# Null key added by heads: one row of weights instead of a product per group, in a cross-attention and feed-forward kernel

## The chip, the cores and the metric

The kernel runs on the 8 cores of one Trainium2 chip, one batch element on each. No core talks to another; all weights are loaded by every core. The time is that of the slowest core in device microseconds, the median of several executions.

## The reference, cut to what matters

Per batch element: 56 query rows of width 128 and 1500 context rows of width 128; 16 heads of width 64. A null key and a null value, the same for all heads, are put ahead of the context.

```python
x = stable_layernorm(x, g_in)
q = x @ Wq                                   # 56 x 1024
kv = context @ Wkv
k, v = jnp.split(kv, 2, axis=-1)
k = jnp.concatenate([nk, k], axis=2)         # nk = null_kv[0], for every head
v = jnp.concatenate([nv, v], axis=2)         # nv = null_kv[1], for every head
sim = jnp.einsum('bhid,bhjd->bhij', q * SCALE, k)
attn = jax.nn.softmax(sim, axis=-1)
out = jnp.einsum('bhij,bhjd->bhid', attn, v)
out = out.transpose(0, 2, 1, 3).reshape(b, n, HEADS * DIM_HEAD) @ Wo
return stable_layernorm(out, g_out)
```

The result is added to x, normalised, and goes through a feed-forward layer with weights rounded to -1, 0, 1 and activations rounded to 8 bits.

## The kernel before

The 16 heads times 56 queries make 896 rows, cut into 7 tiles of 128 rows. For each tile t, TensorE makes the scores against all 1500 context rows and the null key (score_tile), VectorE finds the row maxima, ScalarE takes the exponentials with row sums (exp). Each probability is kept as two float16 parts, a high one (ScalarE, VectorE) and a low one (GpSimd, VectorE). DMA transposes on SP's queue, three for each of tiles 0 to 5, one after another, bring them into pT; tile 6 is turned on TensorE. Then context_sum multiplies the turned probabilities with the raw context, 36 products of 128x128 for a tile, and VectorE's drain_attn(t) scales the sum into attnT with the reciprocals of the row sums. The value weights come after that: values_of(g) multiplies attnT by wv head by head, ScalarE copies the result (copy_values), and project(g) multiplies it by Wo and adds into one bank, output. This is done in four groups of tiles, GROUPS; READY says how many heads are complete after each (4, 9, 13, 16), and whole pairs of heads go through project.

Reciprocals are spread over partitions by spread_sums(t): inv_rows, the reciprocals repeated along 128 columns, is transposed into the bank side, and beside it one column with the null key's probability (null_prob, by GpSimd) becomes a row. ScalarE copies both (copy_spread: spread and null_row). values_of starts each group with products of the null value with null_row, one for the even and one for the odd heads, before the heads are added to them.

Each engine runs a list written out by hand, and semaphores join them. What sets the order around the change, on TensorE: score_tile(4), the last bank of context_sum(0), spread_sums(1), context_sum(1), score_tile(5), spread_sums(2), context_sum(2), score_tile(6), spread_sums(3), context_sum(3), values_of(0), turning tile 6, spread_sums(4), context_sum(4), weight_total, values_of(1), project(0), spread_sums(5), context_sum(5), values_of(2), spread_sums(6), context_sum(6), project(1), values_of(3), project(2), project(3). context_sum(1) to context_sum(5) wait for the drain of the tile before (attn_drained), as they share a bank. project(0) waits for weights_mean, which VectorE makes behind drain_attn(4). After project(3) VectorE's chain of the norms and the feed-forward layer follows.

Of the kernel before, what the change touches and what calls it, by code (L numbers as in the profile page):

```python
# [14 lines left out]
P = 128  # L15
N, D = 56, 128
# [23 lines left out]

PROBS = 3
# [14 lines left out]
READY = [0] + [t1 * P // N for _, t1 in GROUPS]  # L56
# [17 lines left out]
def build(nc, a, out):  # L74

    with ExitStack() as stack:
# [21 lines left out]
        wo = sb("wo", [P, PAIRS, D])  # L98
        null_value = sb("null_value", [1, DH])
# [44 lines left out]
        null_row = sb("null_row", [1, ROWS])  # L144
# [42 lines left out]
        null_value_loaded = sem("null_value_loaded")  # L187
# [47 lines left out]
        null_row_ready = sem("null_row_ready")  # L235
# [75 lines left out]
        values_bank = scores[:, 4, 0:PAIRS * N].rearrange("p (k n) -> p k n", n=N)  # L311
# [11 lines left out]
        def _(sp):  # L323
# [22 lines left out]
            sp.dma_start(wo[:], a["wo"]).then_inc(wo_loaded, 16)  # L346
            sp.dma_start(ffn[:], a["ffn"]).then_inc(ffn_loaded, 16)
            sp.dma_start(null_value[:], a["null_value"]).then_inc(null_value_loaded, 16)
            sp.dma_start(gout[0:N, :], a["gout"]).then_inc(gout_loaded, 16)
            for t in range(TILES):  # L350
                if t not in TURNED:
                    for b in range(BANKS):
                        transposed(t, b)

# [75 lines left out]
        def _(act):  # L430
# [58 lines left out]
            def copy_spread(t):  # L489
                act.wait_ge(inv_spread, t + 1)  # L490
                if t >= 2:
                    act.wait_ge(attn_drained, t - 1)
                nc.scalar.copy(spread[:, t % 2, :], side[:, 0:P]).then_inc(spread_copied, 1)  # L493
                nc.scalar.copy(null_row[0:1, rows_of(t)], side[0:1, P:2 * P]).then_inc(null_row_ready, 1)

            def copy_values(g):
                pairs = slice(pairs_ready[g], pairs_ready[g + 1])
                act.wait_ge(values_filled, g + 1)
                nc.scalar.copy(values[:, pairs, :], values_bank[:, pairs, :]).then_inc(values_ready, 1)
# [21 lines left out]
            for t in range(2, TILES - 1):  # L521
# [3 lines left out]
                copy_spread(t - 2)  # L525
            exp(TILES - 1, 0)
# [9 lines left out]
            copy_spread(5)  # L536
            copy_values(1)
# [318 lines left out]
        def _(pe):  # L856
# [61 lines left out]
            def spread_sums(t):  # L918

                if t > 0:  # L920
                    pe.wait_ge(spread_copied, t)
                    pe.wait_ge(null_row_ready, t)
# [50 lines left out]
            def values_of(g):  # L973
                if g == 0:
                    pe.wait_ge(wv_loaded, 16)
                    pe.wait_ge(null_value_loaded, 16)

                    pe.wait_ge(exp_done, exps(5, 1))
                else:
                    pe.wait_ge(values_ready, g)  # L980
                h0, h1 = READY[g], READY[g + 1]
                pe.wait_ge(null_row_ready, GROUPS[g][1])
                pairs = [((h0 + 1 - e) // 2, (h1 + 1 - e) // 2) for e in range(2)]
                for e, (p0, p1) in enumerate(pairs):
                    nulls = null_row[:].rearrange("a (p e n) -> a e p n", e=2, n=N)[:, e, p0:p1, :]
                    nc.tensor.matmul(values_bank[half[e], p0:p1, :], null_value[:], nulls, start=True, stop=False)
                pe.wait_ge(attn_drained, GROUPS[g][1])
                for e, (p0, p1) in enumerate(pairs):
                    for p in range(p0, p1):
                        h = 2 * p + e  # L990
                        last = nc.tensor.matmul(values_bank[half[e], p, :], wv[:, h, :],  # L991
                                                attnT[:, h * N:(h + 1) * N], start=False, stop=(p == p1 - 1))
                last.then_inc(values_filled, 1)

            def project(g):
                if g == 0:
                    pe.wait_ge(wo_loaded, 16)

                    pe.wait_ge(weights_mean, 1)
                pe.wait_ge(values_ready, g + 1)  # L1000
# [32 lines left out]
            score_tile(4)  # L1033
            context_sum(0, (2,))
# [18 lines left out]
            values_of(2)  # L1053
            spread_sums(6)
            context_sum(6)
            project(1)
# [71 lines left out]
```

## Time and profile before

| | |
|---|---|
| median of 3 runs | 76.58 us (76.24 to 76.7) |
| profiled execution, its own time | 76.45 us |
| its spans by core | 72.8 to 74.9 us |
| page: span | 74.8 us |
| TensorE matmul busy | 62.2 us, 83% |
| VectorE, ScalarE, GpSimd busy | 47.5, 34.1, 26.3 us |

The page shows one core. A span is the time from a core's first to its last instruction. PEclk is the granted clock of TensorE in tenths of 2.4 GHz, in 40 slices of 1.87 us. Busy matmuls overlap, so the chain of waits, not the busy share, tells what ended last.

### The profile page before, as it was taken

The page shows a single profiled execution, that of the slowest core. Times are in us where ns is not written, and L with a number is a line of the kernel's source. Part 1 is how long each engine was busy: PE and PEld are TensorE (multiplying, and loading weights), DVE is VectorE, ACT ScalarE, POOL GpSimd, SP SyncE. Part 2 cuts the span into 40 slices and gives each one's busy share as a digit, 9 for nine tenths or more (in the row PEclk, how much of TensorE's full clock was granted, in tenths as well). Part 3 has the DMA queues.
Part 4 walks back from the last instruction along what each step waited for, and adds up shares of the span by engine and source line. Part 5 has one row for each costly group of instructions (what it writes and reads, how often), then busy time and mean ns, then how long its engine had stood idle before and what let it go on. Part 6 is the DMA issues. An engine that isn't in the chain of part 4 may idle for free.

```text
span 74.8 us, 1887 instructions; the slowest of 8 cores (72.8 to 74.9 us)
## 1 busy us (share of the span) xinstructions
PE 62.2 (83%) x558; PEld 51.1 (68%) x558; DVE 47.5 (63%) x122; ACT 34.1 (46%) x75; POOL 26.3 (35%) x40
## 2 busy tenths in 40 slices
PE   2998889994999879809999999699998999929630
PEld 1764667893878778609989898579897868717410
DVE  0341654889783999998957878757201168776730
ACT  3400442926997197078972584976112054004010
POOL 3330000029209709754793356810596002020000
PEclk9999999999857999995699999999999999999999
DMA  0778998998129961997969999799100000000000
GB/s 0 177 165 275 347 261 316 213 334 330 29 47 191 182 119 40 189 203 145 87 136 204 182 194 193 142 193 76 28 13 0 0 0 0 0 0 0 0 9 15
DMA packets 20525, 9.41 MB, mean 126 GB/s; under 512 B 19196, under 2 KB 19364, under 8 KB 20516
## 3 DMA queue, kind: packets, MB, share of 16 engines
q1 hardware_dynamic: 20516, 9.30, 60.4%
q8 instruction: 5, 0.08, 0.6%
q14 instruction: 4, 0.03, 0.1%
HBM read 4.55 MB, written 0.03 MB: 61 GB/s over the span
## 4 chain that ended last, share of the span: by engine, by line
PE 52%; DVE 27%; issue 12%; ACT 4%; DVEq 1%; ACTq 0%
DVE part_neg L619 10%; PE attn L859 7%; PE scores L899 5%; PE attn L966 4%; PE attn L968 4%; PE attn L967 4%; PE scores L900 4%; PE scores L901 4%; PE scores L1002 2%; DVE ctx_parts L613 2%; PE scores L991 2%; PE scores L914 2%; PE side L882 2%; PE attn L882 2%; PE scores L868 1%
## 5 line engine op out<-in xcount | busy, mean ns | idle before, releaser
L389 POOL TENSOR_TENSOR halves<-probs,halves 128x512 f16<-128x512 f32 x11 | 14.2, 1288 | 12.9 <-DVE halves L650 10.6
L966 PE MATMUL attn<-pT,ctx_parts 128*128 128x128 f16 x72 | 13.9, 232 | 2.9 <-DVE attnT L684 2.1
L464 ACT ACTIVATE probs<-scores,neg_max 128x1501 f32<-128x1501 f32 (+2 forms) x11 | 11.6, 1055 | 8.8 <-DVE neg_max L630 7.5
L619 DVE TENSOR_REDUCE part_neg<-scores 128x1 f32<-128x1501 f32 (+2 forms) x11 | 12.4, 1147 | 3.1 <-PE scores L904 3.0
L967 PE MATMUL attn<-pT,ctx_parts 128*128 128x128 f16 x72 | 13.9, 232 | 0.0
L968 PE MATMUL attn<-pT,ctx_parts 128*128 128x128 f16 x72 | 13.8, 232 | 0.0
L859 PE MATMUL attn<-ones 128*128 128x256 bf16 x80 | 11.9, 312 | 1.5 <-DVE ones L701 1.5
L859 PEld LDWEIGHTS attn<-ones 128*128 128x128 bf16 x80 | 8.5, 111 | 3.9 <-issue 1.9
L966 PEld LDWEIGHTS attn<-pT,ctx_parts 128*128 128x128 f16 x72 | 7.6, 106 | 3.4 <-issue 3.2
L899 PE MATMUL scores<-ctxT_hi,qk_hi 128*128 128x512 f32 (+1 forms) x21 | 9.6, 459 | 0.3 <-DVE qk_lo L598 0.2
L900 PE MATMUL scores<-ctxT_lo,qk_hi 128*128 128x512 f32 (+1 forms) x21 | 8.8, 421 | 0.0
L901 PE MATMUL scores<-ctxT_hi,qk_lo 128*128 128x512 f32 (+1 forms) x21 | 8.7, 413 | 0.0
L967 PEld LDWEIGHTS attn<-pT,ctx_parts 128*128 128x128 f16 x72 | 7.5, 105 | 0.0
L968 PEld LDWEIGHTS attn<-pT,ctx_parts 128*128 128x128 f16 x72 | 7.5, 105 | 0.0
L475 ACT CAST halves<-probs 128x1024 f16<-128x1024 f32 x6 | 6.3, 1046 | 0.8 <-ACT probs L464 0.6
L899 PEld LDWEIGHTS scores<-ctxT_hi,qk_hi 128*128 128x128 f32 x21 | 4.2, 202 | 1.4 <-issue 0.6
L901 PEld LDWEIGHTS scores<-ctxT_hi,qk_lo 128*128 128x128 f32 x21 | 4.4, 208 | 1.0
L659 DVE TENSOR_TENSOR halves<-probs,halves 128x512 f16<-128x512 f32 x7 | 4.8, 684 | 0.3 <-ACT halves L475 0.3
L493 ACT COPY spread<-side 128x128 f32<-128x128 f32 x7 | 1.8, 260 | 7.0 <-PE side L929 7.0
L366 POOL TENSOR_TENSOR rstd<-var_eps,minus_half 56x1 f32<-56x1 f32 x3 | 1.7, 551 | 9.4 <-DVE var_eps L787 5.6
L900 PEld LDWEIGHTS scores<-ctxT_lo,qk_hi 128*128 128x128 f32 x21 | 4.4, 208 | 0.6
L370 POOL TENSOR_TENSOR ctx_scale<-ctx_square,minus_half 128x1 f32<-128x1 f32 x1 | 0.6, 565 | 11.1 <-DVE ctx_square L607 11.1
(152 smaller groups left out, 113.3 us busy)
## 6 DMA issues: line engine op xcount, KB each, us to landing
ctx<-in_ctx SPq DMA_DIRECT2D x1, 768.0 KB, 9.9
ffn<-in_ffn SPq DMA_DIRECT2D x1, 768.0 KB, 13.3
ctxT<-in_ctxT SPq DMA_DIRECT2D x1, 512.0 KB, 5.7
wqk<-in_wqk SPq DMA_DIRECT2D x1, 512.0 KB, 7.6
wv<-in_wv SPq DMA_DIRECT2D x1, 512.0 KB, 11.9
wo<-in_wo SPq DMA_DIRECT2D x1, 512.0 KB, 12.3
head<-in_wqk SPq DMA_DIRECT2D x1, 288.0 KB, 2.7
pT<-halves SPq DMA_TRANSPOSE x18, 3.3
```

The source lines that it names most:

```text
L389: pool.tensor_tensor(halves[:, i, b, 1, :], probs[:, t % PROBS, b * BANK:(b + 1) * BANK], halves[:, i, b, 0, :], ALU.subtract).then_inc(lo ...
L464: nc.scalar.activation(probs[:, t % PROBS, b0 * BANK:c1], score_span(t, (b0, b1)), ACT.Exp, bias=neg_max[:, t:t + 1], accum_out=part_sum[: ...
L475: nc.scalar.copy(halves[:, i, 0:BANKS - 1, 0, :], probs[:, t % PROBS, 0:(BANKS - 1) * BANK].rearrange("p (b n) -> p b n", n=BANK)).then_in ...
L619: dve.tensor_reduce(part_neg[:, t, n:n + 1], score_span(t, (b0, b1)), AX.X, ALU.max, negate=True).then_inc(maxima_found, 1)
L659: dve.tensor_tensor(halves[:, i, b, 1, :], probs[:, t % PROBS, b * BANK:(b + 1) * BANK], halves[:, i, b, 0, :], ALU.subtract).then_inc(vec ...
L859: nc.tensor.matmul(bank[:, 0:2 * P], warm[:, 0:P], warm, start=True, stop=True)
L899: nc.tensor.matmul(dst, qk_hi[:, rows], ctxT_hi[:, keys], start=True, stop=False)
L900: nc.tensor.matmul(dst, qk_hi[:, rows], ctxT_lo[:, keys], start=False, stop=False)
L901: last = nc.tensor.matmul(dst, qk_lo[:, rows], ctxT_hi[:, keys], start=False, stop=True)
L966: nc.tensor.matmul(dst, ctx_parts[:, 0, c, :], pT[:, b, 0, i, rows], start=(c == 0), stop=False)
L967: nc.tensor.matmul(dst, ctx_parts[:, 0, c, :], pT[:, b, 1, i, rows], start=False, stop=False)
L968: last = nc.tensor.matmul(dst, ctx_parts[:, 1, c, :], pT[:, b, 0, i, rows], start=False, stop=(c == CHUNKS - 1))
```

## The change

The null key's part of the output is no longer added to each head's values. For head h and query n it is null_prob[h, n] times (null value times the 64 rows of Wo of head h). null_output makes the second factor once, 16 heads by 128 columns, from a band matrix that is loaded behind Wo (the null value stands in two columns of an otherwise zero strip, and a window of 16 columns moves over it, one place for each pair). null_prob of all tiles is transposed once, at spread_sums(5), into 7 rows of 128; ScalarE copies them (copy_nulls); two small DMAs on SP lay them out as 16 heads by 56 queries (null_flat, null_heads); and one product of the two in project(3) adds them to output. The groups now hold 4, 4, 4 and 4 heads. values_of(2) moves behind context_sum(6), and the last group's values go to bank 0 of the scores.

```diff
-READY = [0] + [t1 * P // N for _, t1 in GROUPS]
+READY = [0] + [t1 * P // (2 * N) * 2 for _, t1 in GROUPS]
...
-        values_bank = scores[:, 4, 0:PAIRS * N].rearrange("p (k n) -> p k n", n=N)
+        values_bank = [scores[:, k, 0:PAIRS * N].rearrange("p (k n) -> p k n", n=N)
+                       for k in (4,) * (len(GROUPS) - 1) + (0,)]
...
-            sp.dma_start(wo[:], a["wo"]).then_inc(wo_loaded, 16)
+            sp.dma_start(wo_nulls[:], a["wo"]).then_inc(wo_loaded, 16)
             sp.dma_start(ffn[:], a["ffn"]).then_inc(ffn_loaded, 16)
-            sp.dma_start(null_value[:], a["null_value"]).then_inc(null_value_loaded, 16)
...
+            sp.wait_ge(null_rows_ready, 1)
+            sp.dma_start(null_flat[:].rearrange("a (t p) -> a t p", p=P), null_rows[:]).then_inc(null_flat_filled, 16)
+            sp.wait_ge(null_flat_filled, 16)
+            sp.dma_start(null_heads[:], null_flat[:].rearrange("a (h n) -> a h n", n=N)).then_inc(null_heads_filled, 16)
 
             sp.wait_ge(result_ready, 1)
...
                 nc.scalar.copy(spread[:, t % 2, :], side[:, 0:P]).then_inc(spread_copied, 1)
-                nc.scalar.copy(null_row[0:1, rows_of(t)], side[0:1, P:2 * P]).then_inc(null_row_ready, 1)
+
+            def copy_null_output():
+                act.wait_ge(null_out_filled, 1)
+                nc.scalar.copy(null_out[:], side[0:H, P:P + D]).then_inc(null_out_ready, 1)
+
+            def copy_nulls():
+
+                act.wait_ge(inv_spread, TILES - 1)
+                nc.scalar.copy(null_rows[:], side[0:TILES, P:2 * P]).then_inc(null_rows_ready, 1)
...
                 copy_spread(t - 2)
+                if t == 2:
+                    copy_null_output()
...
             copy_spread(5)
+            copy_nulls()
             copy_values(1)
...
                 pe.wait_ge(inv_rows_ready, t + 1)
-                pe.wait_ge(null_prob_ready, t + 1)
-                nc.tensor.transpose(side[:, 0:P], inv_rows[:, t, :], ident)
-                nc.tensor.transpose(side[0:1, P:2 * P], null_prob[:, t:t + 1], ident).then_inc(inv_spread, 1)
+                if t == TILES - 2:
+
+                    pe.wait_ge(null_prob_ready, TILES)
+                    nc.tensor.transpose(side[0:TILES, P:2 * P], null_prob[:], ident)
+                nc.tensor.transpose(side[:, 0:P], inv_rows[:, t, :], ident).then_inc(inv_spread, 1)
+
+            def null_output():
+
+                pe.wait_ge(wo_loaded, 16)
+
+                pe.wait_ge(spread_copied, 1)
+                for p in range(PAIRS):
+                    last = nc.tensor.matmul(side[0:H, P:P + D], wo_nulls[:, PAIRS * D + H - 2 - 2 * p:PAIRS * D + 2 * H - 2 - 2 * p],
+                                            wo[:, p, :], start=(p == 0), stop=(p == PAIRS - 1))
+                last.then_inc(null_out_filled, 1)
...
             def values_of(g):
...
+                elif g < len(GROUPS) - 1:
+                    pe.wait_ge(values_ready, g)
                 else:
-                    pe.wait_ge(values_ready, g)
+
+                    pe.wait_ge(turned_lo_ready, turns(TILES - 1, 0))
                 h0, h1 = READY[g], READY[g + 1]
-                pe.wait_ge(null_row_ready, GROUPS[g][1])
                 pairs = [((h0 + 1 - e) // 2, (h1 + 1 - e) // 2) for e in range(2)]
-                for e, (p0, p1) in enumerate(pairs):
-                    nulls = null_row[:].rearrange("a (p e n) -> a e p n", e=2, n=N)[:, e, p0:p1, :]
-                    nc.tensor.matmul(values_bank[half[e], p0:p1, :], null_value[:], nulls, start=True, stop=False)
...
             def project(g):
...
+                if g == len(GROUPS) - 1:
+                    pe.wait_ge(null_heads_filled, 16)
+                    nc.tensor.matmul(output, null_heads[:], null_out[:], start=False, stop=False)
                 pe.wait_ge(values_ready, g + 1)
...
             score_tile(4)
+            null_output()
             context_sum(0, (2,))
...
             context_sum(5)
-            values_of(2)
             spread_sums(6)
             context_sum(6)
+            values_of(2)
             project(1)
```

TensorE behind score_tile(4) (L904 before, L930 now, is its last product), before the change. side and attn are banks; L966 to L968 are the products of context_sum, whose next nine rows repeat them.

```order
L904 MATMUL scores<-head,q 128x1
L966 MATMUL attn<-pT,ctx_parts 128x128
L967 MATMUL attn<-pT,ctx_parts 128x128
L968 MATMUL attn<-pT,ctx_parts 128x128
...
L928 MATMUL side<-identity,inv_rows 128x128
L929 MATMUL side<-identity,null_prob 1x128
```

And now:

```order
L930 MATMUL scores<-head,q 128x1
L968 MATMUL side<-wo_nulls 16x128 x8
L1007 MATMUL attn<-pT,ctx_parts 128x128
L1008 MATMUL attn<-pT,ctx_parts 128x128
L1009 MATMUL attn<-pT,ctx_parts 128x128
...
L960 MATMUL side<-identity,inv_rows 128x128
```

Eight products (null_output) have come ahead of the last bank of tile 0's sum, and the transposition of one null column behind it has gone.

TensorE from the end of tile 5's sum to the first product after the attention (L859, L885), before the change; the 36 rows of tile 6's sum, written to scores, are cut.

```order
L968 MATMUL attn<-pT,ctx_parts 128x128
L986 MATMUL scores<-null_row,null_value 64x112 x2
L991 MATMUL scores<-attnT,wv 64x56 x4
L928 MATMUL side<-identity,inv_rows 128x128
L929 MATMUL side<-identity,null_prob 1x128
...
L1002 MATMUL scores<-wo,values 56x128 x2
L986 MATMUL scores<-null_row,null_value 64x56
L986 MATMUL scores<-null_row,null_value 64x112
L991 MATMUL scores<-attnT,wv 64x56 x3
L1002 MATMUL scores<-wo,values 56x128 x4
L859 MATMUL attn<-ones 128x256 x32
```

And now:

```order
L1009 MATMUL attn<-pT,ctx_parts 128x128
L960 MATMUL side<-identity,inv_rows 128x128
...
L1030 MATMUL scores<-attnT,wv 64x56 x4
L1043 MATMUL scores<-wo_nulls,values 56x128 x2
L1030 MATMUL scores<-attnT,wv 64x56 x4
L1043 MATMUL scores<-wo_nulls,values 56x128 x2
L1040 MATMUL scores<-null_out,null_heads 56x128
L1043 MATMUL scores<-wo_nulls,values 56x128 x2
L885 MATMUL attn<-ones 128x256 x32
```

The third group's values (L991, now L1030) went from ahead of tile 6's sum to behind it, the null products of each group (L986) went away, and one null product (L1040) came ahead of the last output products.

## Rows read from the trace of the kernel before

**Rows 1.** The page: its head, and the clock of section 2, 40 slices

```profile
span 74.8 us, 1887 instructions; the slowest of 8 cores (72.8 to 74.9 us)
PEclk9999999999857999995699999999999999999999
```

**Rows 2.** Spans by core, with mean granted clock

```profile
core 1: 74.8 us, clock 0.952
core 2: 74.9 us, clock 0.974
```

**Rows 3.** Timeline, TensorE, core 1: start, duration, line, idle before and releaser

```profile
33.64 0.27 PE L966 MATMUL attn<-pT,ctx_parts 128*128 128x128 f16 x1 [2.10 <-DVE attnT L684]
...
37.17 0.48 PE L899 MATMUL scores<-ctxT_hi,qk_hi 128*128 128x512 f32 x1
```

**Rows 4.** Timeline, TensorE, core 0: the same two places

```profile
33.46 0.22 PE L966 MATMUL attn<-pT,ctx_parts 128*128 128x128 f16 x1 [2.10 <-DVE attnT L684]
...
35.44 0.48 PE L899 MATMUL scores<-ctxT_hi,qk_hi 128*128 128x512 f32 x1
```

**Rows 5.** Timeline, core 2, 30 to 34 us: TensorE, ScalarE and VectorE

```profile
30.77 0.22 PE L966 MATMUL attn<-pT,ctx_parts 128*128 128x128 f16 x1
...
32.58 1.51 ACT L464 ACTIVATE probs<-scores,neg_max 128x1501 f32<-128x1501 f32 x1 [2.81 <-DVE neg_max L630]
...
33.36 0.33 DVE L684 SCALAR_TENSOR_TENSOR attnT<-attn,inv_ctx,spread 128x128 f32<-128x128 f32 x1
```

**Rows 6.** Core 2: chain that ended last (start, duration), and TensorE's waits

```profile
34.82 6.15 DMA pT<-halves
...
PE attn L966 <- DMA pT<-halves: 1.2, 1, 1.2
```

**Rows 7.** Line L929, core 2: weight loads, ns min/median/max, first and last start

```profile
L929 PEld LDWEIGHTS side<-identity,null_prob x7: 90/113/139, 28.4 to 56.9; 128*1 128x1 f32 x7
```

**Rows 8.** Chain, core 2, 51.5 to 57.4 us

```profile
52.00 0.42 PE scores L986 x3
52.43 0.53 PE scores L991 x10
52.96 0.48 PE scores L1002 x4
...
53.70 0.11 PE side L929
...
55.76 0.07 PE attn L968
...
56.42 0.45 PE scores L991 x8
56.88 0.29 PE side L928
```

**Rows 9.** Timeline, core 2: VectorE's mean, ScalarE's copy of tile 5's spread

```profile
52.42 0.15 DVE L694 TENSOR_SCALAR wmean<-scores 128x3 f32<-128x3 f32 x1
...
53.95 0.27 ACT L493 COPY spread<-side 128x128 f32<-128x128 f32 x1 [2.32 <-PE side L929]
```

**Rows 10.** Chain, core 2, 59 to 62 us

```profile
59.29 0.57 PE scores L1002 x4
...
61.06 0.63 PE scores L1002 x4
```

**Rows 11.** Core 2: SP's output DMA (timeline, waits), landing of all 18 transposes

```profile
72.48 0.34 SPq L356 DMA_DIRECT2D out<-result  x1
...
SPq L357 <- DMA out<-result: 1.3, 1, 1.3
...
DMA to landing us min/median/max: 3.1/3.4/6.2
```

**Rows 12.** Core 2: the last transpose (timeline), landing of the last two

```profile
49.19 2.01 SPq L335 DMA_TRANSPOSE pT<-halves  x1
...
DMA to landing us min/median/max: 3.9/4.2/4.5
```

More of the change, by code:

```diff
@@ L39 @@
 COLUMNS = 64
+NULL_BANDS = 32
 PROBS = 3
@@ L97, in build @@
         wv = sb("wv", [P, H, DH])
-        wo = sb("wo", [P, PAIRS, D])
-        null_value = sb("null_value", [1, DH])
+        wo_nulls = sb("wo_nulls", [P, PAIRS * D + NULL_BANDS])
+        wo = wo_nulls[:, 0:PAIRS * D].rearrange("p (k d) -> p k d", d=D)
         ctxT = sb("ctxT", [P, BANKS * BANK])
@@ L143, in build @@
         values = sb("values", [P, PAIRS, N])
-        null_row = sb("null_row", [1, ROWS])
+        null_rows = sb("null_rows", [TILES, P])
+        null_flat = sb("null_flat", [1, ROWS])
+        null_heads = sb("null_heads", [H, N])
+        null_out = sb("null_out", [H, D])
         inv_rows = sb("inv_rows", [P, TILES, P])
@@ L186, in build @@
         wo_loaded = sem("wo_loaded")
-        null_value_loaded = sem("null_value_loaded")
         gout_loaded = sem("gout_loaded")
@@ L234, in build @@
         spread_copied = sem("spread_copied")
-        null_row_ready = sem("null_row_ready")
+        null_out_filled = sem("null_out_filled")
+        null_out_ready = sem("null_out_ready")
+        null_rows_ready = sem("null_rows_ready")
+        null_flat_filled = sem("null_flat_filled")
+        null_heads_filled = sem("null_heads_filled")
         attn_ready = sem("attn_ready")
@@ L498, in copy_values @@
                 act.wait_ge(values_filled, g + 1)
-                nc.scalar.copy(values[:, pairs, :], values_bank[:, pairs, :]).then_inc(values_ready, 1)
+                nc.scalar.copy(values[:, pairs, :], values_bank[g][:, pairs, :]).then_inc(values_ready, 1)
             act.wait_ge(constants_set, 2)
@@ L921, in spread_sums @@
                     pe.wait_ge(spread_copied, t)
-                    pe.wait_ge(null_row_ready, t)
+                    if t == 1:
+                        pe.wait_ge(null_out_ready, 1)
+                    if t == TILES - 1:
+                        pe.wait_ge(null_rows_ready, 1)
                 else:
@@ L990, in values_of @@
                         h = 2 * p + e
-                        last = nc.tensor.matmul(values_bank[half[e], p, :], wv[:, h, :],
-                                                attnT[:, h * N:(h + 1) * N], start=False, stop=(p == p1 - 1))
+                        last = nc.tensor.matmul(values_bank[g][half[e], p, :], wv[:, h, :],
+                                                attnT[:, h * N:(h + 1) * N], start=True, stop=True)
                 last.then_inc(values_filled, 1)
@@ L996, in project @@
                 if g == 0:
-                    pe.wait_ge(wo_loaded, 16)
                     pe.wait_ge(weights_mean, 1)
+                if g == len(GROUPS) - 1:
+                    pe.wait_ge(null_heads_filled, 16)
+                    nc.tensor.matmul(output, null_heads[:], null_out[:], start=False, stop=False)
                 pe.wait_ge(values_ready, g + 1)
@@ L1097 @@
                     Wkv[:, :H * DH].T.reshape(PAIRS, P, D).transpose(1, 0, 2)], axis=2)
+    bands = np.zeros((P, NULL_BANDS), f32)
+    bands[:DH, H - 2], bands[DH:, H - 1] = null_kv[1], null_kv[1]
     shared = {
@@ L1102 @@
         "wv": Wkv[:, H * DH:].reshape(D, H, DH),
-        "wo": np.asarray(L0_xattn_Wo).reshape(PAIRS, P, D).transpose(1, 0, 2),
-        "null_value": null_kv[1:2],
+        "wo": np.concatenate([np.asarray(L0_xattn_Wo).reshape(PAIRS, P, D).transpose(1, 0, 2).reshape(P, -1), bands], axis=1),
         "gout": np.tile(np.asarray(L0_xattn_g_out), (N, 1)),
```

1 line of the change is left out of this document (removed).

## The prediction

> **What bounds the kernel now.** I read the page first. TensorE is the busiest engine, and its granted clock has two dips: slices 10 to 12 and slices 18 to 19 [rows 1]. Spans by core say that the time is not one number: the page is that of core 1, 74.8 us, the longest is core 2 with 74.9 [rows 2], the shortest takes 72.8 [rows 1]. The profiled execution took 76.45 us, so 1.55 us lie around the longest span; the median of the three timed runs is 76.58, 0.13 above it, and I keep the sum against 76.45.
>
> Then I asked where cores 1 and 0 part. Core 0 is one of the short ones. Both enter the sum of tile 1 after a wait of 2.1 us for the scaled output of tile 0. From there to the first score product of tile 5, core 1 needs 33.64 to 37.17, 3.53 us, and core 0 33.46 to 35.44, 1.98 us [rows 3, 4]. It is the same 36 products: core 1 runs most of them at half the granted clock (1.2 GHz, the second dip of rows 1), core 0 at the full 2.4 GHz. That is 1.55 us out of at most 2.0 by which core 1 is longer than any. The clock fell at the end of those 2.1 us in which TensorE stood idle. Cores 5, 6 and 7 show the same dip.
>
> Core 2 has the same idle time but no dip. It lost its time elsewhere: the last transpose of tile 2, issued at 34.82, landed 6.15 us later, and TensorE waited 1.2 us for it [rows 6], where the median transpose takes 3.4 [rows 11].
>
> Last, the tail. From 50 us on, TensorE's own order sets the end: tile 4's sum, value products, output products, tile 5's sum, and then a hole. The sum of tile 5 ends at 55.83; the values of the third group (L991) start at 56.42, because VectorE must first scale tile 5; the next transposition (L928) comes at 56.88 [rows 8]. After tile 6's sum the chain holds output products, null products, values, ScalarE's copy and the last output products from 61.06 [rows 10].
>
> **The change part by part.**
>
> *Clock dip.* The eight products of null_output (two passes each, 16) go just ahead of tile 0's last four chunks, which began at 30.77; once they and the transpositions behind them were through, TensorE was idle until the scaling of tile 0, at 33.36, had ended [rows 5]. The idle time shrinks from 2.1 [rows 3] to about 0.5 us (2.1 + 0.35 − 2.0). The dip followed that idle time, so I take it away: −1.55 on cores 1, 5, 6 and 7; its other end is 0.
>
> *null_output's own cost.* A pass over 128 columns with one column of weights advances the chain by 0.11 (L929) [rows 8], one with 56 columns by 0.57/4 = 0.14 [rows 10]. With 16 columns I take 0.125, between them: 16 × 0.125 = 2.0 us (1.76 to 2.24). Tile 0's last 12 products then start at 32.77 and last 0.67. VectorE's scaling follows a sum's last start by about 0.32, so it comes near 33.7 instead of 33.36 [rows 5]. Term: +0.35, from +0.1 to +0.6. One column still needs a load of 113 ns in the median [rows 7]. The Trainium skill, "TensorE: Matmul & The Clock Gate", section "LDWEIGHTS (loading the stationary operand)", says that a load's time goes with its number of columns; by that rule 16 columns load in an estimated 13 ns, the pass would stay at its stream, and the term would be +0.1. The trace does not agree at the small end, as the 113 ns show.
>
> ScalarE now waits for these products before the exp of tile 3. null_output's last pass starts near 32.65, the copy comes about 0.3 later and holds ScalarE 0.16, so that exp starts near 33.1 instead of 32.58 [rows 5]. Behind it stand tile 3's high parts, and behind those GpSimd's low part and the transpose of tile 3, up to 0.45 late. The transposes go one after another to the last, tile 5's third, issued at 49.19 [rows 12]. It landed at most 4.5 us later, 53.7, and its 12 products begin at 55.83 − 0.67 = 55.16, by the terms below at 54.65: 0.95 us cover the 0.45. I cost it at nothing; uncovered it costs up to 0.45.
>
> *Removed transpositions of one null column.* Seven become one. Those of tiles 2, 4 and 6 stand on the path: 3 × 0.11 = −0.33 [rows 8]. Those of tiles 0, 1 and 3 lie beside VectorE's work; that of tile 5 stays, with 7 columns. ScalarE's seven small copies become two, none on the path.
>
> *Values of group 1.* The null products (0.42) go, and four heads instead of five save 0.53/5 = 0.10 [rows 8]: 0.52. But the first output product also waits for VectorE's mean at 52.42 + 0.15 [rows 9], about 52.7 with the signal, against 52.96 in the chain. So 0.3 are sure; one small ScalarE copy less ahead of the turned tile's high parts moves VectorE too. Term −0.40 (−0.3 to −0.52).
>
> *Values of group 2 behind the last sum.* From 55.83 to 56.88 nothing of the old order is left [rows 8]: −1.05, of which 0.45 comes back at the end.
>
> *The end.* Between tile 6's sum and the last output products lay 61.06 − 59.29 = 1.77 [rows 10]. Now there stand four heads 0.45, output 0.57, four heads 0.45, output 0.48, and the null product, two passes 0.24: 2.19. ScalarE's last copy is hidden by the last two, and VectorE's scaling of tile 6 by the first two. Term +0.42 (0 to +0.5).
>
> *Two chained DMAs.* The last copy of probabilities is done near 53.44 + 0.16 + 0.25 = 53.85: the spread copy of 53.95 [rows 9], moved up by the 0.51 of the terms before it. The output's DMA shows issue 0.34 and wait 1.3 [rows 11]; two in a row end near 57.2. They are needed at 57.62 + 1.95 = 59.57. Term 0, with 2.4 us to spare. Beyond the transposes nothing but the output's DMA stands behind them on SP. The weight load grows by 3% and one small load goes: 0, it lands tens of microseconds early.
>
> Core 1: −1.55 + 0.35 − 0.33 − 0.40 − 1.05 + 0.42 = −2.56, span 72.24. Core 2 waits for its transpose anyway, which absorbs the +0.35 and the −0.11 of tile 2: −1.25, 73.65 if that transpose is as late again. If it lands as elsewhere, 1.2 comes off and +0.24 comes back: 72.7. So the slowest core is near 72.65, plus 1.55: **74.2 us**.
>
> **Rivals.**
> *A. The forecast*, 74.2, by itself 73.4 to 74.8.
> *B. One core still pays.* Either one transpose of tile 2 in eight cores is late as on core 2 (73.65 + 1.55 = 75.2), or the dip stays, since something else than this idle time calls it (74.8 − 1.01 = 73.8, 75.35). For it: the executions are only 0.46 us apart, so some core pays each time; core 2's transpose is one in eight. Against it: that dip is the only one that cores 1, 5, 6 and 7 have and the others lack.
> *C. The cover is thin.* If tile 5's last transpose lands 6.2 us after its issue, the most that any took, instead of 4.5, it is 0.45 + 1.7 − 0.95 = 1.2 us late: 75.4 alone, 76.4 together with B, no change.
> *D. Slower: the DMA pair is late.* Its place is the null product ahead of the last output products. From 53.85 to 59.57 each may take 2.86; from 3.9 us each, the pair eats core 2's 1.25 and 1% more. A transpose has 3.4 in the median and 6.2 at most [rows 11]; at 6.2 each it ends at 66.25, 6.7 late, near 81.9. Against it: the pair moves 3.5 KB each on an emptied queue, a transpose 256 KB.
> *E. The change does less:* only the hole at 55.83 closes, and null_output and the end take most of it back: 76.45 − 1.05 + 0.42 + 0.35 = 76.2.
>
> **How the numbers follow.** A 0.45, B 0.36, C and E together 0.12, D 0.07. The range 73.4 to 75.5 holds A and B. A measurement here tells 1% from no change, so faster means below 75.8. Faster 0.83, same 0.10, slower 0.07.
>
> **What will show it.** In the changed trace: no granted clock of 0.5 between 33 and 38 us on any core; L968's eight products filling 30.8 to 32.8; the scaling of tile 0 0.35 later relative to the sum before it; L960 right behind tile 5's sum, without a hole; no wait of TensorE for VectorE there; the null product never waiting for a DMA; 2.2 us from tile 6's sum to the last output products. A new wait for pT in tile 5's sum, or a dip elsewhere, would make the forecast wrong.

## The result, and the profile after

The changed kernel takes 73.38 us in the median (73.37 to 73.77, 4 runs) against 76.5 (76.24 to 76.7, 4 runs) of the kernel before beside it: ratio 0.961 [0.955, 0.966], 3.1 us less. The forecast was 74.2, of a range of 73.4 to 75.5; the median lies on its low edge, 0.02 us below 73.4. Executions in which one half of the chip ran longer at a lower clock are left out of the ratios, intervals and means here, but not of the medians. The trace below is of the execution of 73.77 us, the longest of the four.

Page, its head and its clock; below them three of the spans by core. They answer to [rows 1, 2].

```profile
span 72.2 us, 1866 instructions; the slowest of 8 cores (70.8 to 72.2 us)
PEclk9999999999999999999999999999999999999999
...
core 2: 72.2 us, clock 0.998
core 3: 71.3 us, clock 0.969
...
core 5: 70.8 us, clock 0.973
```

No core now has a clock of 0.5 between 33 and 38 us (the second dip), where four had it. The cores lie within 1.4 us instead of 2.1. The longest are now those (0, 1, 2, 4) whose clock stays full until the products are over; those that keep the first dip, at 18 to 23 us, are shorter. The last section says what is known of it.

Timeline of core 2 around null_output, which answers to [rows 5]: TensorE's loads and products, VectorE's row maximum of tile 3, ScalarE's copy and exp, VectorE's scaling of tile 0, and TensorE's first product of tile 1's sum (start, duration, line, idle before and releaser). Below it the same row maximum and scaling on core 3, which keeps the first dip.

```profile
29.49 1.64 PEld L968 LDWEIGHTS side<-wo_nulls 128*16 128x16 f32 x16
29.49 1.92 PE L968 MATMUL side<-wo_nulls 128*16 128x128 f32 x16
...
29.66 1.70 DVE L645 TENSOR_REDUCE part_neg<-scores 128x1 f32<-128x1501 f32 x1
...
31.50 0.25 ACT L512 COPY null_out<-side 16x128 f32<-16x128 f32 x1 [2.59 <-PE side L968]
...
31.87 1.51 ACT L479 ACTIVATE probs<-scores,neg_max 128x1501 f32<-128x1501 f32 x1
...
32.65 0.33 DVE L710 SCALAR_TENSOR_TENSOR attnT<-attn,inv_ctx,spread 128x128 f32<-128x128 f32 x1
...
33.23 0.22 PE L1007 MATMUL attn<-pT,ctx_parts 128*128 128x128 f16 x1 [0.93 <-DVE attnT L710]
```

```profile
30.33 1.70 DVE L645 TENSOR_REDUCE part_neg<-scores 128x1 f32<-128x1501 f32 x1
...
33.51 0.35 DVE L710 SCALAR_TENSOR_TENSOR attnT<-attn,inv_ctx,spread 128x128 f32<-128x128 f32 x1
```

The sixteen passes fill what was idle time: TensorE waits 0.93 us for the scaling instead of 2.1. The last pass starts 1.92 − 0.27 = 1.65 after the first, 0.11 us a pass, 1.76 in all.

Chain that ended last, core 2, 51 to 60 us (start, duration, piece), against [rows 8, 10]:

```profile
51.36 0.38 PE scores L1030 x8
51.74 0.22 issue
51.97 0.61 PE scores L1043 x4
...
52.79 0.11 PE side L960
...
55.11 0.12 PE side L960
...
57.24 0.38 PE scores L1030 x8
...
58.05 0.28 PE scores L1030 x8
58.33 0.42 PE scores L1043 x4
58.75 0.35 PE scores L1040 x2
59.10 0.59 PE scores L1043 x4
```

Tile 5's sum ends at 55.11 and tile 6's starts at 55.23: the hole of 55.83 to 57.28 (1.45 us) is 0.12. From tile 6's sum to the last output products it is 57.24 to 59.10, 1.86, where it was 1.77 and 2.19 was forecast. The 0.22 of issue at 51.74 is the wait for VectorE's mean.

### The profile page after: what moved, and what is told of

It reads as the page before. It is cut to its first block, busy times and chain, and to the rows that moved or that the text cites. A ratio compares the mean times of both kernels' runs of the same rounds, so it can differ in the third digit from the quotient of the medians.

```text
span 72.2 us, 1866 instructions; the slowest of 8 cores (70.8 to 72.2 us)
## 1 busy us (share of the span) xinstructions
PE 59.9 (83%) x554; PEld 49.3 (68%) x554; DVE 47.9 (66%) x122; ACT 33.5 (46%) x70; POOL 27.3 (38%) x40
## 2 busy tenths in 40 slices
DMA packets 20570, 9.44 MB, mean 131 GB/s; under 512 B 19233, under 2 KB 19408, under 8 KB 20560
## 4 chain that ended last, share of the span: by engine, by line
PE 33%; DMA 18%; DVE 12%; SPq 10%; ACT 9%; issue 8%; POOL 5%; DVEq 1%; ACTq 0%; POOLq 0%
DMA ctxT<-in_ctxT 9%; SPq L345 9%; DMA pT<-halves 8%; ACT probs L479 5%; PE scores L925 4%; PE scores L1043 3%; PE scores L926 3%; PE scores L927 3%; PE attn L1007 3%; ACT halves L490 3%; DVE part_neg L645 2%; POOL halves L404 2%; PE attn L1009 2%; PE attn L1008 2%; PE scores L940 2%
## 5 line engine op out<-in xcount | busy, mean ns | idle before, releaser
L404 POOL TENSOR_TENSOR halves<-probs,halves 128x512 f16<-128x512 f32 x11 | 14.7, 1334 | 11.0 <-DVE halves L676 8.9
L1007 PE MATMUL attn<-pT,ctx_parts 128*128 128x128 f16 x72 | 12.6, 219 | 2.8 <-DMA pT<-halves 1.1
L885 PE MATMUL attn<-ones 128*128 128x256 bf16 x80 | 12.1, 318 | 1.5 <-DVE ones L727 1.5
L1009 PE MATMUL attn<-pT,ctx_parts 128*128 128x128 f16 x72 | 12.6, 219 | 0.0
L1008 PE MATMUL attn<-pT,ctx_parts 128*128 128x128 f16 x72 | 12.6, 219 | 0.0
L885 PEld LDWEIGHTS attn<-ones 128*128 128x128 bf16 x80 | 8.7, 113 | 3.9 <-issue 1.9
L1007 PEld LDWEIGHTS attn<-pT,ctx_parts 128*128 128x128 f16 x72 | 7.0, 98 | 3.9 <-issue 3.9
L925 PE MATMUL scores<-ctxT_hi,qk_hi 128*128 128x512 f32 (+1 forms) x21 | 9.0, 428 | 0.7 <-DVE qk_lo L624 0.5
L926 PE MATMUL scores<-ctxT_lo,qk_hi 128*128 128x512 f32 (+1 forms) x21 | 8.2, 389 | 0.0
L927 PE MATMUL scores<-ctxT_hi,qk_lo 128*128 128x512 f32 (+1 forms) x21 | 8.1, 388 | 0.0
L1008 PEld LDWEIGHTS attn<-pT,ctx_parts 128*128 128x128 f16 x72 | 7.0, 98 | 0.0
L1009 PEld LDWEIGHTS attn<-pT,ctx_parts 128*128 128x128 f16 x72 | 7.0, 98 | 0.0
L710 DVE SCALAR_TENSOR_TENSOR attnT<-attn,inv_ctx,spread 128x128 f32<-128x128 f32 x6 | 2.0, 340 | 3.8 <-PE attn L1009 3.8
L927 PEld LDWEIGHTS scores<-ctxT_hi,qk_lo 128*128 128x128 f32 x21 | 3.9, 188 | 0.8
```

The lines of the kernel that those rows point to most:

```text
L404: pool.tensor_tensor(halves[:, i, b, 1, :], probs[:, t % PROBS, b * BANK:(b + 1) * BANK], halves[:, i, b, 0, :], ALU.subtract).then_inc(lo ...
L885: nc.tensor.matmul(bank[:, 0:2 * P], warm[:, 0:P], warm, start=True, stop=True)
L925: nc.tensor.matmul(dst, qk_hi[:, rows], ctxT_hi[:, keys], start=True, stop=False)
L926: nc.tensor.matmul(dst, qk_hi[:, rows], ctxT_lo[:, keys], start=False, stop=False)
L927: last = nc.tensor.matmul(dst, qk_lo[:, rows], ctxT_hi[:, keys], start=False, stop=True)
L1007: nc.tensor.matmul(dst, ctx_parts[:, 0, c, :], pT[:, b, 0, i, rows], start=(c == 0), stop=False)
```

## The experiments

Each was timed beside the kernel before on the same chip; the changed kernel itself was timed again beside those of the second chip alone. "Mean" and "slowest" are the cores' mean span and the longest one, averaged over the runs that are compared. The kernel before has 73.66 and 74.76 beside the first four kernels (one product, order back, both of these, and the fill in the kernel before), 73.46 and 74.28 on a second chip beside the three on the DMAs and the one on the first dip, and 73.5 and 74.7 beside the last four.

### The fill against the dip

One product in place of eight (the result leaves out 14 of the 16 heads' null parts):

```diff
-                for p in range(PAIRS):
+                for p in range(1):
...
-                                            wo[:, p, :], start=(p == 0), stop=(p == PAIRS - 1))
+                                            wo[:, p, :], start=True, stop=True)
```

> The change with one product of null_output in place of eight (seven eighths of the null key's output are left out), so that TensorE stands idle again for about 1.9 us ahead of tile 1's sum. Theory 1 (half of the gain is the clock): on about half of the cores the granted clock falls to half right behind that idle time, for some 3.5 us, they lose 1.3 to 1.5 us, and the time goes to 74.4 to 75.0 us. Theory 2 (the clock dip has another cause, the gain is in the tail alone): no dips there, 73.0 to 73.5 us, since 1.5 us of products beside other work have gone.

73.96 us (73.73 to 74.3), ratio 0.970 [0.966, 0.973]. TensorE waits 1.9 us for attnT on every core, and two cores of eight, 2 and 7, have the second dip. Core 7's windows (busy time of five engines, clock, DMA share, GB/s), and spans:

```profile
32.00:34.00 2.00, 0.64 (x12) 0.68 (x13) 2.00 (x5) 1.80 (x3) 1.62 (x2) 1.00 0.78 149
34.00:36.00 2.00, 2.00 (x25) 2.00 (x23) 1.81 (x3) 2.00 (x4) 0.96 (x1) 0.57 1.38 194
...
core 2: 72.2 us, clock 0.944
...
core 7: 72.5 us, clock 0.972
```

TensorE is busy 0.64 of 2 us, then the clock is near 1.2 GHz for much of the next 4. The two dipped cores are the slowest of the chip; the others take 70.3 to 71.0. Over the compared runs the mean is 71.29, as the changed kernel's 71.32 in its own runs, and the slowest 72.47 instead of 71.95. Against the kernel before beside each, the slowest is 2.29 lower here and 2.64 lower for the changed kernel on the second chip. The fill buys 0.35 to 0.6 us, in the maximum over the cores alone: the dip is back, as the first theory said, but it costs less than its 74.4 to 75.0.

The same fill put into the kernel before (its result is not used, the output is unchanged):

```diff
             score_tile(4)
+            pe.wait_ge(wo_loaded, 16)
+            pe.wait_ge(null_row_ready, 1)
+            for p in range(PAIRS):
+                nc.tensor.matmul(side[0:H, 2 * P:2 * P + D], wo[:, 0, 0:H], wo[:, p, :], start=(p == 0), stop=(p == PAIRS - 1))
             context_sum(0, (2,))
```

> The kernel before with eight products of the same size that nobody reads, put at the place of null_output; nothing else is changed. Theory 1 (clock): the dip behind the idle time of TensorE goes on every core, and the slowest core with it: 75.0 to 75.6 us against 76.5. Theory 2: no gain, 76.5 to 76.9 us.

75.5 us (75.09 to 75.76), ratio 0.989 [0.985, 0.993]; mean −0.55, slowest −0.86. No core has the second dip. Over the profiles of all fourteen kernels, none of the 64 cores with the fill has it, and 12 of the 48 without. The wait for attnT ahead of it stands on all 48, 1.9 to 2.4 us long, so it is followed by the dip on some cores only; what decides on which stays open.

### The order of the third group's values

Changed kernel with values_of(2) ahead of tile 6's sum again:

```diff
             context_sum(5)
+            values_of(2)
             spread_sums(6)
             context_sum(6)
-            values_of(2)
             project(1)
```

> The change with the third group's values ahead of tile 6's sum again, as before. By the tail's sum the wait for VectorE's scaling of tile 5 comes back, 1.05 to 1.2 us, and 0.4 us less stand at the end: 73.4 + 0.7 = 74.1 us (73.9 to 74.4). If the place of the values does nothing: 73.4. The clock stays full between 33 and 38 us under both.

74.63 us, ratio 0.979 [0.974, 0.984]: 1.05 us of mean over the changed kernel in its own runs, more than the 0.7 expected. Part of that is not the order: in its profiled execution SP waited 1.5 to 2.1 us for the output's DMA on five cores, against 1.1 to 1.2 on the others, and why is open. From the scaling of tile 4 to the row maximum over output, where the order acts, it takes 9.44 to 9.79 us on the eight cores, the changed kernel 8.27 to 8.53. With both this and the one product:

> The change with both taken back: one product of null_output and the third group's values ahead of tile 6's sum. If the two effects are separate, it is the sum of the two losses: 75.1 to 75.7 us, and what is left to the kernel before, about 1 us, is the null products and small transpositions and copies that the change took away. If they cover each other, it is no slower than the worse of the two alone.

74.92 us, ratio 0.983 [0.978, 0.988]; two cores have the second dip. It lies below the 75.1 to 75.7 of two separate losses, and its mean, 72.49, is close to that of the order alone, 72.37.

The opposite edit, the order alone in the kernel before:

> The kernel before with one edit: values_of(2) behind context_sum(6). Null products, their transpositions and copies, and the groups of 5, 4 and 3 heads stay; nothing fills TensorE's wait at 31 to 33 us. Theory 1, the order pays by itself, as putting it back in the changed kernel cost 1.05 us of the mean span: mean span 1.0 to 1.1 us below the kernel before, some 72.6. Theory 2, the order needs the cheaper groups: the 1.45 us from tile 5's sum to tile 6's closes to about 0.25, but two null products (0.22) and four heads (0.45) now stand behind tile 6's sum, and the last group's values wait for ScalarE's copy of the third's, as both use one bank: it gives back 0.7 or more, so mean span only 0.3 to 0.6 below. The dip at 33 to 38 us should be there on some cores, as in the kernel before, so the slowest span gains no more than the mean. Time 75.4 by theory 1, 76.0 by theory 2.

75.91 us, ratio 0.994 [0.991, 0.997]; mean −0.45, slowest −0.50: theory 2. VectorE's timeline from the scaling of tile 4 to the row maximum over output (L776, L802) measures the tail free of where the core started. Kernel before, core 3; this kernel, core 1; both edits of the changed kernel undone, core 3; the changed kernel, core 3:

```profile
50.50 0.34 DVE L684 SCALAR_TENSOR_TENSOR attnT<-attn,inv_ctx,spread 128x128 f32<-128x128 f32 x1
...
60.12 0.28 DVE L776 TENSOR_REDUCE row_max<-scores 56x1 f32<-56x128 f32 x1 [0.55 <-PE scores L1002]
```

```profile
50.09 0.34 DVE L684 SCALAR_TENSOR_TENSOR attnT<-attn,inv_ctx,spread 128x128 f32<-128x128 f32 x1
...
59.31 0.28 DVE L776 TENSOR_REDUCE row_max<-scores 56x1 f32<-56x128 f32 x1 [1.38 <-PE scores L1002]
```

```profile
50.98 0.34 DVE L710 SCALAR_TENSOR_TENSOR attnT<-attn,inv_ctx,spread 128x128 f32<-128x128 f32 x1
...
60.47 0.28 DVE L802 TENSOR_REDUCE row_max<-scores 56x1 f32<-56x128 f32 x1 [0.54 <-PE scores L1043]
```

```profile
50.55 0.34 DVE L710 SCALAR_TENSOR_TENSOR attnT<-attn,inv_ctx,spread 128x128 f32<-128x128 f32 x1
...
58.82 0.28 DVE L802 TENSOR_REDUCE row_max<-scores 56x1 f32<-56x128 f32 x1 [0.59 <-PE scores L1043]
```

These are 9.62, 9.22, 9.49 and 8.27 us. The order alone brings 0.40, the null products' removal (with the groups of 4) alone 0.13 to 0.17 (9.45 on core 1), both together 1.35. They are not a sum of two: in the order of the change everything after tile 6's sum is on the path, and there the null products cost most. Chain of the kernel with the order alone, core 1:

```profile
55.98 0.34 PE scores L986 x4
...
57.12 0.19 issue
57.31 0.41 PE scores L986 x3
...
58.58 0.63 PE scores L1002 x4
```

From 55.98 to 58.58 it is 2.60, against 1.86 in the changed kernel. It holds 0.75 of null products and two waits for ScalarE's copies; the changed kernel has neither, but 0.35 of its own null product.

Both edits in the kernel before, fill and order:

> The kernel before with both: eight products into an unread part of side ahead of tile 0's last chunks (the output is unchanged, their result is overwritten) and values_of(2) behind context_sum(6). If the two act in different places and add up, its ratio is near the product of theirs alone: the filled kernel gave 0.989, so 0.975 by theory 1 (74.6 us) and 0.983 by theory 2 (75.2 us), no granted clock of 0.5 at 33 to 38 us on any core. What then is left to the changed kernel's 0.961 to 0.966 is the price of the null products, their transpositions and copies in every group: 1.0 us by theory 1, 1.5 us by theory 2. If instead the gain of one is hidden by the other (the end set by VectorE or a transpose), the ratio stays at the better of the two, 0.986.

74.76 us, ratio 0.980 [0.974, 0.986], mean −0.77, slowest −1.43. In the time and the slowest span the two add up (0.989 × 0.994 = 0.983; −0.86 and −0.50), in the mean not quite: −0.55 and −0.45 would be −1.00.

### The two chained DMAs

A third small DMA chained between them:

```diff
+            sp.dma_start(null_again[:].rearrange("a (t p) -> a t p", p=P), null_flat[:].rearrange("a (t p) -> a t p", p=P)).then_inc(null_again_filled, 16)
+            sp.wait_ge(null_again_filled, 16)
```

null_heads is then filled from null_again.

> The change with a third small DMA in the chain between null_rows and null_heads (one more copy of the 896 values in one partition). By the forecast's term the pair had 2.4 us to spare, a third of 1.65 us would be hidden: same time as the change. By the changed trace a small DMA takes 2.0 to 2.5 us to the next one's start and the last product waits within 0.7 us of need, on one core already 0.2 us: then TensorE waits 1.3 to 2.3 us for null_heads on every core, and the time goes up by 1.3 to 2.2 us, to 74.7 to 75.6.

74.89 us, ratio 0.987 [0.981, 0.994]; TensorE waits for null_heads on all cores, 1.0 to 1.4 us. SP's timeline shows where the forecast's 2.4 us went; two rows of the changed kernel's core 2, then the same two of its core 7:

```profile
53.55 0.88 SPq L366 DMA_DIRECT2D null_flat<-null_rows  x1
56.02 0.61 SPq L368 DMA_DIRECT2D null_heads<-null_flat  x1
...
52.63 0.88 SPq L366 DMA_DIRECT2D null_flat<-null_rows  x1
55.92 0.61 SPq L368 DMA_DIRECT2D null_heads<-null_flat  x1
```

From one issue to the next are 2.5 and 3.3 us, and the second lands 2.0 and 1.8 us after its issue: 58.0 on core 2, where the null product starts at 58.75. About 0.7 us are to spare; core 7 waits 0.2. The third DMA costs 1.2 us of mean over the changed kernel on the same chip.

The null transposition moved ahead of project(0), and ScalarE's copy of it ahead of copy_spread(5), so that the pair starts earlier:

```diff
             values_of(1)
+            turn_nulls()
             project(0)
...
-                if t == TILES - 2:
-
-                    pe.wait_ge(null_prob_ready, TILES)
-                    nc.tensor.transpose(side[0:TILES, P:2 * P], null_prob[:], ident)
```

> The change with the transposition of the null probabilities moved from spread_sums(5) to ahead of project(0), where TensorE waits 0.2 to 0.3 us for VectorE's mean, and ScalarE's copy of them ahead of copy_spread(5). If that wait is a hole, 0.2 us go from every core, and the two DMAs start 0.7 us earlier, so that no core waits for them: 73.2 us, 0.2 to 0.3 below the change. If ScalarE or the bank's new wait takes the hole's place: no gain.

73.3 us, ratio 0.967 [0.962, 0.973], against the changed kernel beside it:

> The changed kernel as it is, on the chip of these runs, to compare with: 73.2 to 73.6 us, no core with a granted clock of 0.5 between 33 and 38 us.

73.13 us (72.89 to 73.55), ratio 0.966 [0.960, 0.972]. The time is the same (slowest 71.73 and 71.64). No core waits for null_heads with the earlier pair, but in this profile of the changed kernel none does either, so the 0.2 us of core 7 above is not tested. The pair is near the path and not on it.

### Keeping TensorE busy ahead of the first dip

```diff
                 m = PIECE_OF_KEY[n]
+                if n == 2:
+                    pe.wait_ge(ctx_square_ready, 1)
+                    keep_warm(9, attn)
```

> The change with nine products of ones in the 1.2 us in which TensorE waits for the last queries, ahead of the first clock dip (18 to 23 us). Theory 1 (a dip costs its time): no first dip on any core, scores 1.1 us earlier, 0.5 to 1 us off: 72.4 to 72.9. Theory 2 (from the changed trace: the four cores without this dip were the longer ones, 71.6 to 72.2 against 70.8 to 71.4 us, since GpSimd and VectorE then collide at 24.8 us and the transposes start 0.9 us later): all cores like those, 73.4 to 73.9 us, no gain or slower.

73.8 us, ratio 0.974 [0.967, 0.981], mean 71.42 against 71.05. The first dip is gone on all cores, and nothing is won: theory 2.

### The end of the program

The terms above leave about half a microsecond of mean open. It lies behind the last product. Spans of core 3 and the issue of the output's DMA: kernel before, changed kernel, and the kernel before with twelve more waits on SP.

```profile
core 3: 73.1 us, clock 0.977
...
70.82 0.34 SPq L356 DMA_DIRECT2D out<-result  x1
...
q14 instruction: 4, 0.03, 0.2%
```

```profile
core 3: 71.3 us, clock 0.969
...
69.52 0.38 SPq L371 DMA_DIRECT2D out<-result  x1
...
q14 instruction: 5, 0.04, 0.2%
```

```profile
core 3: 72.1 us, clock 1.000
...
70.39 0.34 SPq L358 DMA_DIRECT2D out<-result  x1
```

From issue to the span's end (the exit) are 2.28, 1.78 and 1.71 us; the DMA's own wait is 1.1 in each. In the records of SP, the next instruction after that wait comes 0.45 us later on every core in the kernel before and 0.04 us later in the changed one. Queue 14 carries loads of instructions, 8 KB each; both kernels have the same number of them, but the last one of the kernel before starts 0.4 us behind the span's end (so its page counts four) and that of the changed one at 57.1 us. The edit of the third:

```diff
+            for _ in range(12):
+                sp.wait_ge(wo_loaded, 16)
             sp.wait_ge(result_ready, 1)
```

> The kernel before with twelve waits on a semaphore that is long up, on SP just ahead of its wait for the result; nothing else. A gap found in all traces: in the kernels made from the one before, a span ends 2.21 to 2.28 us after the output's DMA is issued (SP's wait for it 1.1), in those made from the changed one 1.73 to 1.79; the last load of SP's instructions (8 KB) falls at the very end there, and near 57 us here. Theory 1, the length of SP's program sets it: the changed kernel's SP program is longer by two DMAs and two waits, less one load, which moves the point where SP needs its next page of instructions away from the end. Then twelve more instructions do it too: 1.75 us, every core's span 0.45 to 0.5 us shorter, ratio 0.994. Theory 2, it is the number of DMAs or of semaphores, or the changed code elsewhere: the waits change nothing, 2.25 us and ratio 1.000.

75.73 us, ratio 0.991 [0.987, 0.995], mean −0.42. Twelve instructions that do nothing make the kernel before faster. With two chained DMAs instead, as the change has them (they copy the null value into tiles that nothing reads):

> The kernel before with two chained small DMAs on SP behind the last transpose (the null value copied to two new tiles that nobody reads), each waited for, as the changed kernel has them. By theory 1 of the run with the waits, and also if DMAs alone count: from the issue of the output's DMA to the end of the span 1.75 us in place of 2.25, ratio 0.994, and the last 8 KB load of instructions near 53 us. If the cause lies elsewhere in the changed kernel (its TensorE or ScalarE programs): 2.25 us and ratio 1.000. The two DMAs run near 52 to 56 us, when nothing else is on the queue, and cost nothing by either.

75.84 us, ratio 0.986 [0.977, 0.995], a wide interval that rests on two executions, so the time shows little here; the trace shows more: 1.67 to 1.77 us on all eight cores, and the last load at 53 to 55 us. The change brings the same gain by accident: its two DMAs and waits lengthen SP's program.

The records of SP also show where the 0.45 us go when the end is rid of them. Counted along SP's program, they stand behind its 76th recorded instruction in the kernel before and in both edits of it. In the kernel before that is the wait for the output's DMA. With the twelve waits it is one of these: between two of them, whose semaphore is long up, lie 0.45 us on every core, at 48.7 us on core 3. With the two DMAs it lies between the wait for the first and the issue of the second, 0.47 us on every core. In the changed kernel the 76th is the issue of null_heads, and behind that SP has nothing to do for 13 us or more.

I read it so: at this point SP goes from one block of instructions to the next, which takes 0.45 us and is followed by the load of a further one. That the place in the program decides is shown; that the fetch of instructions fills the 0.45 us is read from the loads on queue 14 behind it and was not tested.

The Trainium skill, "Runtime: NRT & Kernel Launch", section "Instruction fetch mechanics", says that going over such a boundary is mostly hidden. The traces agree for the changed kernel, where it falls into 13 us without work for SP, and not for the kernel before, where it costs 0.45 us at the end.

## Why the prediction came out 0.8 us high

Where it went, on a core without a second dip in either profile, core 3: 73.1 to 71.3. From the scaling of tile 0 to that of tile 3 −0.10, to that of tile 4 −0.52, to the row maximum −1.35, from there to the output's DMA 0, and the exit −0.50. The start of that stretch differs by +0.67, of which null_output is 0.19; the rest lies ahead of the change, and the cores of the kernel before differ by up to 1.0 us among themselves there.

- **Clock dip, −1.55 on four cores.** Right in mechanism: the fill takes the dip away, and what followed the 2.1 us of idle time no longer does. Its worth in the time is smaller, since other cores are close behind: 0.35 to 0.6 us (one product against eight) and 0.9 (fill alone in the kernel before).
- **null_output, +0.35.** Mis-sized, for two reasons. A pass took 0.11, not 0.125. And the forecast let tile 0's sum set the time of its scaling, where VectorE's own list does: from tile 3's row maximum to tile 0's scaling it works through 2.99 us on all cores of the kernel before, and the same on cores 0, 1, 2 and 4 of the changed one. Only on the four with the first dip does the sum come later than VectorE, 3.17 to 3.19: 0 and +0.19. By the rule of the Trainium skill, "TensorE: Matmul & The Clock Gate", section "LDWEIGHTS (loading the stationary operand)", that a load's time goes with its columns, the prediction had +0.1. That was nearer, though not by its mechanism, as a load of 16 columns takes 97 ns and not 13.
- **exp of tile 3, up to +0.45, costed at nothing.** Right: it starts 0.84 us after VectorE's neg_max on the cores with the first dip, and 0.41 on the others, as in the kernel before; on core 3 the stretch from tile 0 to tile 3 is no longer for it.
- **Transpositions −0.33, and the tile 3 to tile 4 stretch.** That of tile 2 is there, −0.10. The stretch from tile 3 to tile 4 lost 0.52 on core 3, of which one transposition explains 0.11. But the kernel before has two values there, 4.83 to 4.85 us on four cores and 4.97 to 5.00 on the other four, so 0.34 to 0.52 went and 0.2 to 0.4 are unexplained. It is as short with both edits undone (4.49 us on core 3), and not with the order alone (4.84): it belongs to the null products and small copies. The first group's null products and what stood behind them in ScalarE's and VectorE's queues had no term. How the rest divides is not settled.
- **Values of group 1, −0.40.** 52.00 to 53.81 was 1.81, now 51.36 to 52.90 is 1.54: −0.27. The wait for the mean, 0.22, takes back what was feared.
- **Hole at tile 5, −1.05 and −0.11.** −1.33: the transposition that stays (L928, now L960) takes 0.12 of the chain, where it took 0.29.
- **The end, +0.42.** +0.09. Four heads took 0.38 and 0.28, not 0.45; the output products 0.43 and 0.42, not 0.57 and 0.48; the null product 0.35, not 0.24.
- **The exit, 0.50.** Not seen. "Beyond the transposes nothing but the output's DMA stands behind them on SP" counted waits, and left out that the length of the program itself can matter. The forecast had no reason for this gain. Without it the median would lie near 73.38 + 0.50 = 73.9, an estimate.
- **DMA pair, 2.4 us to spare.** Wrong: 0.7, and on core 7 nothing. The output's DMA has 0.34 + 1.3, the first of the pair took 2.5 to 3.3 from its issue to the next. So the sign "the null product never waiting for a DMA" failed on one core of eight. Rival D did not happen, but it was nearer than I put it: one more DMA cost 1.2 us of mean.
- **Rival B, one core still pays.** Its first form happened, on four cores, but not at its price of 75.2 us: transposes of tile 2 and a later tile make TensorE wait 1.1 to 1.2 us in all there. No run takes these waits away; that they are why the slowest span of this execution is 72.2 and not 71.3 is read, not tested.

TensorE's waits on core 2 show it:

```profile
PE attn L1007 <- DMA pT<-halves: 1.1, 2, 0.7
```

So the sum hit the places that it named and missed two, the stretch before tile 4 and the exit. The errors of the end (0.33), of null_output (0.2 to 0.35), of the stretch before tile 4 (0.2 to 0.4) and of the exit (0.5) all had the same sign. Together they are more than the 0.8 that the forecast was off; the late transposes gave some of it back, and that the median still lies at the edge of the range is in part luck.

## To carry to other kernels

A rearrangement's worth depends on what else stands in the place that it moves to: the order alone brought 0.4 us and with the null products gone 1.2. Compare every core from one common event to the next, up to the span's very end, before putting a price on parts; there a fixed piece of half a microsecond stood out that no engine's work explains. Here the work that filled an idle stretch of TensorE, needed anyway, paid in the slowest core more than in the mean (0.86 and 0.55 us in the kernel before). Ask of each wait whose list sets its end: the products put in cost nothing where VectorE was later than they were.

## What was not expected of the hardware

**The exit.** 0.45 us stand behind the 76th recorded instruction of SP, and cost time only where SP has no time to spare there: 2.21 to 2.28 us from the output's issue to the span's end with the short program, 1.71 to 1.79 with three or more instructions more, where the output's own wait is 1.1.

**In the changed kernel, cores with the first dip finish first.** Over its compared executions, cores with a mean clock of 0.99 or more average 71.65 us and those between 0.963 and 0.98 average 71.17; on the second chip it is 71.51 and 70.82. In the kernel before it is the other way, 73.0 and 73.3 beside the first four. Where the first dip is missing, TensorE is early, and GpSimd's and VectorE's work on tiles 0 and 1 falls together. GpSimd on core 2, without dip, and on core 3, with it:

```profile
24.84 0.73 POOL L410 TENSOR_TENSOR null_prob<-probs,inv_sum 128x1 f32<-128x1 f32 x1
25.53 1.68 POOL L404 TENSOR_TENSOR halves<-probs,halves 128x512 f16<-128x512 f32 x1
...
26.52 0.97 DVE L676 CAST halves<-probs 128x512 f16<-128x512 f32 x1
```

```profile
24.73 0.19 POOL L410 TENSOR_TENSOR null_prob<-probs,inv_sum 128x1 f32<-128x1 f32 x1
24.88 1.16 POOL L404 TENSOR_TENSOR halves<-probs,halves 128x512 f16<-128x512 f32 x1
...
27.74 0.42 DVE L676 CAST halves<-probs 128x512 f16<-128x512 f32 x1
```

The same operations take 0.73, 1.68 and 0.97 us in place of 0.19, 1.16 and 0.42, each beside work of the other engine. The first transpose of tile 1 is issued at 27.3 instead of 26.1. The run with nine warm products agrees with it (no dip, no gain). But core 5 of the kernel before, also without the first dip, shows the same 0.74, 1.68 and 0.97 us and issues that transpose at 27.0, and there such cores are not the longer ones. So the collision alone does not explain the order of the cores; the late transposes of the four cores (below) do their part, and how the two hang together stays open.

**Transposes.** On core 2 of the changed kernel the seventh to ninth land 6.4, 5.9 and 5.9 us after issue and the fourteenth to sixteenth 5.9, 5.4 and 5.2; the other twelve take 3.1 to 3.8. Cores 0 and 3 show it at nearly the same places (and core 0 at the fourth to sixth, 4.4 to 4.6), core 3 with 4.8 at most. The kernel before has late ones too, its eighth on every core. Their cause stays open.

**A third clock level.** On the second chip some cores have 0.81 of the full clock for some microseconds; changed kernel with the earlier pair, core 5:

```profile
46.00:48.00 2.00, 1.90 (x17) 1.50 (x16) 0.99 (x4) 1.62 (x7) 0.82 (x3) 0.81 0.96 186
```

The Trainium skill, "TensorE: Matmul & The Clock Gate", section "Seeing it yourself", names such a level, 13/16, for a die on which several cores run dense products; the 0.81 agrees. For the 4 to 7 us that it lasts there it costs little: that chip's times are no longer than the first one's. In the profiled execution of the run with nine warm products, four cores have it for 26 us. On the two of them where it covers the tail, the stretch from tile 4's scaling to the row maximum takes 9.52 us in place of 8.26 on cores at full clock.
